# Four graphs in flight on TensorE: another order of turns and banks, the bank wait put last, the last store issued from ScalarE

## What was changed

The lists of turns of VectorE, ScalarE and TensorE are put in another order, and many products get another bank; the turns are the same ones. In nearly all steps of TensorE the waits for operands now stand ahead of `take`, so that the wait for the bank is the last one before the matmul. `u5` waits for its weights, and `adj` for the low part of adj, only at step 0; ScalarE's `weights` step loses one wait that another implies. The last of the five stores is issued by ScalarE and no longer by SyncE. The lists are shown here for the stretch in which graph 3 makes its last two steps; the others change in the same manner.

```diff
 TENSOR
-    adj_low:2.4 w34:1.4 turn:3.3@1 u5:1.4 u3:2.4@5 w4:2.4 w4_low:2.4 adj:3.3@0 adj_low:3.3 w5:2.4@2 back:1@7 w34:2.4
-    u5:2.4 u3:3.3@6 w4:3.3 w4_low:3.3 w5:3.3@3 attend_t0:0@0 w34:3.3 u5:3.3 back:2@5 turn2:1@7 attend_t1:0 column:1@7
-    turn:3.4@5 row:1@1 var:1@6 adj:3.4@7 adj_low:3.4 u3:3.4@6 turn2:2@0 w4:3.4 w4_low:3.4 w5:3.4@7 column:2@0 w34:3.4
-    u5:3.4 var:2@1 turn3:0@4 back_kept:3@0 hop3:0@5 back:3@2 hop3_low:0 row:2@0 out3:0@3 attend_t0:1@4 attend_t1:1
+    w34:1.4 turn:3.3@0 w5:1.4@4 u5:1.4 u3:2.4@5 w4:2.4 w4_low:2.4 adj:3.3@7 adj_low:3.3 w5:2.4@1 back:1@3 w34:2.4 u5:2.4
+    u3:3.3@3 w4:3.3 w4_low:3.3 w5:3.3@4 back:2@2 w34:3.3 u5:3.3 turn2:1@7 attend_t0:0@5 attend_t1:0 column:1@0
+    turn:3.4@7 var:1@2 adj:3.4@4 adj_low:3.4 turn2:2@6 row:1@5 u3:3.4@2 w4:3.4 w4_low:3.4 w5:3.4@7 column:2@3 w34:3.4
+    u5:3.4 turn3:0@4 row:2@3 var:2@0 back_kept:3@7 back:3@2 hop3:0@0 hop3_low:0 attend_t0:1@1 out3:0@2 attend_t1:1
...
+        results = [(g, k) for name, g, k in vector_turns if name == "result"]
...
-                for g, k in [(g, k) for name, g, k in vector_turns if name == "result"]:
+                for g, k in results[:-1]:
...
                 for name, g, k in scalar_turns:
                     steps[name](g, k)
 
+                g, k = results[-1]
+                act.wait_ge(result_set, at("result", g, k))
+                act.dma_start(out[g][:, k * P:(k + 1) * P], tiles(x3[g], k)).then_inc(out_stored[g], 16)
...
                 def turn_state(g, k):
+                    state_ready(pe, g, k)
                     out = take("turn", g, k, ht_lo_set, at("ht_lo", g, k))
-                    state_ready(pe, g, k)
                     turn(out, state[g], turned)
 
                 def adjacent(g, k):
 
-                    out = take("adj", g, k, m_lo_set, at("m_lo", g, k))[:, 0:N]
-                    pe.wait_ge(adj_t_lo_set, NT)
                     if k == 0:
                         pe.wait_ge(h1_hi_set, at("h1_hi", g))
+                        pe.wait_ge(adj_t_lo_set, NT)
                     else:
                         pe.wait_ge(ht_hi_set, at("ht_hi", g, k))
+                    out = take("adj", g, k, m_lo_set, at("m_lo", g, k))[:, 0:N]
                     hop_high(out, ht_hi[g], adj_tr_hi, adj_tr_lo, True)
...
                 def u5(g, k):
-                    pe.wait_ge(gate_u5_set, 1)
                     pe.wait_ge(rh_set, at("rh", g, k))
+                    if k == 0:
+                        pe.wait_ge(gate_u5_set, 1)
```

More of the change, by code:

```diff
@@ L48 @@
 VECTOR = """
[L49 to L63, removed]
+    stats0:0 adj_lo adj_t_lo:0.0 adj_t_lo:0.1 norm0:0 stats0:1 h0_lo:0 power0_lo:0.1 power0_lo:0.0 norm0:1 stats0:2
@@ new lines @@
+    h0_lo:1 bias_lo stats0:3 norm0:2 x1:0 stats1:0 norm0:3 x1:1 h0_lo:2 norm1:0 stats1:1 ht_lo:0.0 x1:2 gate_lo stats1:2
+    norm1:1 m_lo:0.0 h0_lo:3 ht_lo:1.0 norm1:2 rh:0.0 m_lo:1.0 kept:0.0 lift:0.0 state:0.0 ht_lo:2.0 rh:1.0 ht_lo:0.1
+    m_lo:0.1 m_lo:2.0 lift:1.0 kept:1.0 rh:0.1 state:1.0 rh:2.0 kept:0.1 lift:0.1 state:0.1 x1:3 stats1:3 ht_lo:1.1
+    ht_lo:0.2 kept:2.0 lift:2.0 state:2.0 m_lo:0.2 m_lo:1.1 norm1:3 rh:0.2 ht_lo:2.1 rh:1.1 ht_lo:3.0 kept:0.2 lift:0.2
+    m_lo:2.1 state:0.2 lift:1.1 ht_lo:0.3 kept:1.1 state:1.1 m_lo:3.0 m_lo:0.3 rh:2.1 ht_lo:1.2 kept:2.1 rh:0.3 rh:3.0
@@ new lines @@
+    lift:2.1 m_lo:1.2 state:2.1 lift:0.3 kept:0.3 rh:1.2 state:0.3 kept:3.0 ht_lo:2.2 lift:3.0 ht_lo:0.4 m_lo:2.2
+    state:3.0 lift:1.2 m_lo:0.4 kept:1.2 rh:2.2 state:1.2 ht_lo:3.1 rh:0.4 kept:2.2 ht_lo:1.3 lift:2.2 kept:0.4
+    state:2.2 m_lo:3.1 lift:0.4 state:0.4 m_lo:1.3 rh:3.1 ht_lo:2.3 x2:0 stats2:0 rh:1.3 var_eps2:0 kept:3.1 m_lo:2.3
+    lift:3.1 state:3.1 rh:2.3 kept:1.3 ht_lo:3.2 lift:1.3 state:1.3 kept:2.3 lift:2.3 m_lo:3.2 spread:0 square:0
+    state:2.3 ht_lo:1.4 rh:3.2 variance:0 ht_lo:2.4 m_lo:1.4 kept:3.2 lift:3.2 shift:0 state:3.2 rh:1.4 scores_t0:0
@@ L64 @@
+    m_lo:2.4 scores_t1:0 kept:1.4 ht_lo:3.3 lift:1.4 peak:0 state:1.4 nbias:0 rh:2.4 m_lo:3.3 x2:1 inv_t0:0 stats2:1
+    kept:2.4 var_eps2:1 lift:2.4 state:2.4 rh:3.3 values_t0:0 x2:2 inv_t1:0 stats2:2 values_t1:0 var_eps2:2 kept:3.3
+    lift:3.3 state:3.3 spread:1 square:1 x3:0 ht_lo:3.4 variance:1 stats3:0 var_eps3:0 shift:1 m_lo:3.4 scores_t0:1
+    rh:3.4 scores_t1:1 spread:2 h3_lo:0 peak:1 square:2 nbias:1 kept:3.4 lift:3.4 variance:2 inv_t0:1 x1_kept:3
     values_t0:1 x2:3 shift:2 stats2:3 inv_t1:1 var_eps2:3 values_t1:1 scores_t0:2 scores_t1:2 norm2_dve:3 peak:2 x3:1
@@ L66 @@
     x3:2 stats3:2 scores_t0:3 var_eps3:2 peak_t0:3 nbias_t0:3 scores_t1:3 peak_t1:3 norm3_dve:2 inv_t0:3 nbias_t1:3
-    values_t0:3 h3_lo:2 inv_t1:3 values_t1:3 x3:3 stats3:3 var_eps3:3 norm3_dve:3 h3_lo:3 result:2 result:0 result:1
+    values_t0:3 result:0 h3_lo:2 inv_t1:3 values_t1:3 x3:3 stats3:3 var_eps3:3 norm3_dve:3 result:1 h3_lo:3 result:2
     result:3.1 result:3.0
@@ L70 @@
 SCALAR = """
[L71 to L89, removed]
+    adj_hi adj_t_hi:0.0 adj_t_hi:0.1 h0_hi:0 power0_hi:0.1 power0_hi:0.0 h0_hi:1 h0_turned:0 hops0_b:0 bias_hi hops0_a:0
+    h0_turned:1 hops0:1 h0_hi:2 h0_turned:2 hops0:2 h1_hi:0 h0_turned:3 h0_hi:3 gate_hi state0:0 state_hi:0.0
@@ new lines @@
+    power1_copy:0 m_hi:0.0 h1_hi:1 state0:1 r_gate:0.0 state_hi:1.0 m_hi:1.0 h1_hi:2 z_gate:0.0 cand:0.0 r_gate:1.0
+    state_hi:0.1 state0:2 ht_hi:0.1 m_hi:2.0 state_hi:2.0 hops0:3 m_hi:0.1 z_gate:1.0 cand:1.0 r_gate:0.1 r_gate:2.0
+    z_gate:0.1 cand:0.1 z_gate:2.0 state_hi:1.1 ht_hi:1.1 state_hi:0.2 ht_hi:0.2 cand:2.0 m_hi:0.2 m_hi:1.1 ht_hi:2.1
+    r_gate:0.2 h1_hi:3 r_gate:1.1 state_hi:2.1 z_gate:0.2 cand:0.2 m_hi:2.1 z_gate:1.1 state0:3 state_hi:3.0 cand:1.1
+    state_hi:0.3 ht_hi:0.3 r_gate:2.1 m_hi:3.0 m_hi:0.3 state_hi:1.2 r_gate:3.0 z_gate:2.1 ht_hi:1.2 r_gate:0.3 cand:2.1
@@ new lines @@
+    m_hi:1.2 z_gate:0.3 cand:0.3 z_gate:3.0 r_gate:1.2 ht_hi:2.2 state_hi:2.2 cand:3.0 ht_hi:0.4 warm state_hi:0.4
+    z_gate:1.2 m_hi:2.2 cand:1.2 m_hi:0.4 r_gate:2.2 state_hi:3.1 ht_hi:3.1 r_gate:0.4 z_gate:2.2 state_hi:1.3 ht_hi:1.3
+    cand:2.2 z_gate:0.4 cand:0.4 m_hi:3.1 m_hi:1.3 r_gate:3.1 state_hi:2.3 ht_hi:2.3 r_gate:1.3 z_gate:3.1 m_hi:2.3
+    cand:3.1 minus_mean2:0 r_gate:2.3 z_gate:1.3 state_hi:3.2 ht_hi:3.2 cand:1.3 h2:0 z_gate:2.3 cand:2.3 m_hi:3.2
+    state_hi:1.4 ht_hi:1.4 r_gate:3.2 state_hi:2.4 ht_hi:2.4 m_hi:1.4 z_gate:3.2 cand:3.2 r_gate:1.4 raised_t0:0
@@ new lines @@
+    m_hi:2.4 raised_t1:0 z_gate:1.4 ht_hi:3.3 cand:1.4 leaky_t0:0 r_gate:2.4 state_hi:3.3 m_hi:3.3 weights_t0:0
+    z_gate:2.4 cand:2.4 minus_mean2:1 leaky_t1:0 r_gate:3.3 weights_t1:0 z_gate:3.3 cand:3.3 h2:1 minus_mean2:2 tanh:0
+    state_hi:3.4 ht_hi:3.4 minus_mean3:0 m_hi:3.4 h2:2 raised_t0:1 raised_t1:1 r_gate:3.4 h3_hi:0 leaky_t0:1 z_gate:3.4
+    cand:3.4 weights_t0:1 h3_turned:0 leaky_t1:1 weights_t1:1 raised_t0:2 raised_t1:2 hops3:0 leaky_t0:2 tanh:1
+    leaky_t1:2 h2:3 weights_t0:2 minus_mean3:1 weights_t1:2 q:0 h3_hi:1 tanh:2 h3_turned:1 raised_t0:3 raised_t1:3
@@ L90 @@
+    leaky_t0:3 hops3:1 weights_t0:3 leaky_t1:3 h3_hi:2 weights_t1:3 h3_turned:2 hops3:2 tanh:3 q:1 q:2 h3_hi:3
+    h3_turned:3 hops3:3 q:3
 """
 TENSOR = """
-    wake@0 turn_adj:0.1@2 turn_adj:0.0@3 power0:0.0@5 power0:0.1@2 power0_rest:0.1 power0_rest:0.0 hop0_a:0@2 turn0:0@3
-    hop0_a_low:0 hop0_b:0@1 turn0:1@6 hop0:1@0 hop0_low:1 out0:0@3 out0_hops:0 out0:1@2 out0_hops:1 turn0:2@5 hop0:2@4
-    hop0_low:2 out0:2@1 turn0:3@5 turn1:0@2 out0_hops:2 adj:0.0@2 power1@3 adj_low:0.0 hop0:3@1 u3:0.0@4 turn1:1@0
@@ L95 @@
[L95 to L104, removed]
@@ L105 @@
-    adj_low:2.3 w34:3.1 w4_low:1.3 w5:1.3@2 w5:3.1@6 u5:3.1 w34:1.3 u3:2.3@4 w4:2.3 w4_low:2.3 u5:1.3 w5:2.3@3
-    turn:3.2@7 w34:2.3 turn2:0@6 u5:2.3 adj:3.2@2 adj_low:3.2 u3:3.2@1 turn:1.4@7 column:0@4 w4:3.2 w4_low:3.2 adj:1.4@6
-    turn:2.4@3 adj_low:1.4 var:0@5 w34:3.2 w5:3.2@4 u5:3.2 row:0@1 u3:1.4@0 w4:1.4 w4_low:1.4 adj:2.4@7 w5:1.4@3
-    adj_low:2.4 w34:1.4 turn:3.3@1 u5:1.4 u3:2.4@5 w4:2.4 w4_low:2.4 adj:3.3@0 adj_low:3.3 w5:2.4@2 back:1@7 w34:2.4
-    u5:2.4 u3:3.3@6 w4:3.3 w4_low:3.3 w5:3.3@3 attend_t0:0@0 w34:3.3 u5:3.3 back:2@5 turn2:1@7 attend_t1:0 column:1@7
@@ L110 @@
-    turn:3.4@5 row:1@1 var:1@6 adj:3.4@7 adj_low:3.4 u3:3.4@6 turn2:2@0 w4:3.4 w4_low:3.4 w5:3.4@7 column:2@0 w34:3.4
-    u5:3.4 var:2@1 turn3:0@4 back_kept:3@0 hop3:0@5 back:3@2 hop3_low:0 row:2@0 out3:0@3 attend_t0:1@4 attend_t1:1
-    turn2:3@7 out3_hops:0 column:3@7 attend_t0:2@5 var:3@4 attend_t1:2 turn3:1@0 row:3@2 hop3:1@4 hop3_low:1 out3:1@1
-    out3_hops:1 out3_c:0 turn3:2@6 attend_t0:3@7 hop3:2@5 hop3_low:2 attend_t1:3 out3:2@6 out3_hops:2 out3_c:1 out3_c:2
-    turn3:3@2 hop3:3@0 hop3_low:3 out3:3.1@7 q3:3@5 q3_hops:3 out3:3.0@4 out3_hops:3 out3_c:3.1 out3_c:3.0
+    wake@0 turn_adj:0.0@4 turn_adj:0.1@6 power0:0.0@3 power0:0.1@4 power0_rest:0.1 power0_rest:0.0 turn0:0@6 hop0_a:0@7
@@ new lines @@
```

(55 more changed lines are left out.)

37 lines of the change are left out of this document (18 added, 19 removed).

## The program it belongs to

```python
h = relu(layernorm(x)); x = x + L0(h)   # adj and its Chebyshev power on h, three weights, relu
h = relu(layernorm(x)); x = x + L1(h)   # five gated steps, below
h = relu(layernorm(x)); x = x + L2(h)   # attention over 256 nodes, sigmoid
h = relu(layernorm(x)); x = x + L3(h)   # adj powers 1 to 3 on h, four weights
# one gated step of L1; in_matrix and out_matrix are both adj
m = adj @ h
u3 = h @ u3_w.T + u3_b
z = sigmoid([m, m] @ w3_w.T + w3_b + u3)
r = sigmoid([m, m] @ w4_w.T + w4_b + u3)
hv = tanh([m, m] @ w5_w.T + w5_b + (r * h @ u5_w.T + u5_b))
h = (1 - z) * h + z * hv
# attention: e = normalised (x @ a_i)[:, None] + (x @ a_j)[None, :], times adj, plus adj
# alpha = softmax(leaky(e), axis=1); h = sigmoid(alpha @ x)
```

## Baseline

| what | before |
|---|---|
| time, median of 3 | 112.52 us |
| profiled execution, its own time | 112.07 us |
| span of its slowest core (core 2) | 110.3 us |
| spans of the 8 cores | 108.3 to 110.3 us |
| PE, PEld busy | 95%, 90% |
| DVE, ACT, POOL busy | 75%, 69%, 43% |
| chain that ended last | PE 79%, DVE 6%, ACT 5%, POOL 4%, issue 3% |

### Its profile

One profiled execution on the slowest core, in us unless ns is written; L12 is line 12 of the kernel. 1 busy time (PEld: TensorE's weight loads), 2 busy tenths in 40 slices (PEclk: granted clock), 3 DMA queues, 4 the chain that ended last, 5 costly groups with the idle time before them and its releaser, 6 DMA issues.

```text
span 110.3 us, 2469 instructions; the slowest of 8 cores (108.3 to 110.3 us)
## 1 busy us (share of the span) xinstructions
...
## 2 busy tenths in 40 slices
...
## 3 DMA queue, kind: packets, MB, share of 16 engines
...
...
## 4 chain that ended last, share of the span: by engine, by line
PE 79%; DVE 6%; ACT 5%; POOL 4%; issue 3%; POOLq 0%; DVEq 0%
PE psum L809 13%; PE psum L827 8%; PE psum L832 8%; PE psum L828 8%; PE psum L802 7%; PE psum L816 6%; PE psum L988 6%; PE psum L822 6%; PE psum L842 4%; PE psum L1096 3%; PE psum L1042 2%; POOL rstd L365 2%; PE psum L1080 2%; PE psum L1089 2%; PE psum L1018 1%
## 5 line engine op out<-in xcount | busy, mean ns | idle before, releaser
L384 POOL TENSOR_TENSOR state_lo<-state,state_hi 128x256 fp32r<-128x256 f32 x20 | 15.1, 768 | 28.6 <-ACT state_hi L689 28.6
L827 PE MATMUL psum<-m_hi,gate_hi 128*128 128x256 f32 x60 | 19.6, 328 | 0.0
L832 PE MATMUL psum<-m_lo,gate_hi 128*128 128x256 f32 x60 | 17.1, 290 | 0.0
L828 PE MATMUL psum<-m_hi,gate_lo 128*128 128x256 f32 x60 | 17.0, 285 | 0.0
L365 POOL TENSOR_TENSOR rstd<-var_eps,minus_half 128x2 f32<-128x2 f32 x16 | 12.3, 774 | 9.8 <-DVE var_eps L446 9.3
L988 PE MATMUL psum<-rh,gate_u 128*128 128x256 f32 x40 | 12.0, 382 | 0.0
L827 PEld LDWEIGHTS psum<-m_hi,gate_hi 128*128 128x128 f32 x60 | 11.6, 194 | 0.3
L828 PEld LDWEIGHTS psum<-m_hi,gate_lo 128*128 128x128 f32 x60 | 11.7, 194 | 0.2
L832 PEld LDWEIGHTS psum<-m_lo,gate_hi 128*128 128x128 f32 x60 | 11.5, 193 | 0.0
L809 PE MATMUL psum<-adj_tr_hi,ht_hi 128*128 128x256 f32 x40 | 11.3, 305 | 0.0
L706 ACT ACTIVATE z_gate<-psum,gate_b 128x256 f32<-128x256 f32 x20 | 9.3, 473 | 2.2 <-PE psum L832 1.9
...
## 6 DMA issues: line engine op xcount, KB each, us to landing
...
```

The costliest lines, as they stand in the source:

```text
L384: pool.tensor_tensor(state_lo[g], state[g], state_hi[g].bitcast(F32), ALU.subtract).then_inc(state_lo_set, 1)
L827: pe.matmul(out, gate_hi[:, which, :], v_hi, start=start, stop=False, skip_group_check=True)
L828: return pe.matmul(out, gate_lo[:, which, :], v_hi, start=False, stop=False, skip_group_check=True)
L832: return pe.matmul(out, gate_hi[:, which, :], v_lo, start=False, stop=False, skip_group_check=True)
```

## On the chip

The edit saved 1.5% of the run time.

The changed kernel takes 110.47 us (median of 4 runs, 110.14 to 112.36) beside 112.59 us for the kernel before in the same runs: ratio 0.985, 95% interval 0.981 to 0.988. One part of the change is not named in its description above: the list of GpSimd's turns is new as well.

What follows compares the result with a forecast made beforehand. The prediction took TensorE, busy for 95% of the span, to bound the kernel. It summed 112.5 - 0.8 (clock) - 0.7 (idle time) - 0.2 (waits) - 0.1 (store) to 110.7 us, range 109.2 to 112.4 us.

Steps and rivals of the forecast that it cites:

- The clock: Fall to 0.50 at 82 to 84 us, behind a thin TensorE stretch; 1.3 us, 6 in 10 to vanish: 0.8 us.
- The idle time: TensorE's late stretches, 1.5 of 8 us idle, mostly 90 to 92 us; a better order takes perhaps half, 0.7 us.
- The waits: Many waits put in another order: estimated worth 0.2 us, as PE shows no idle time in the middle of the kernel.
- The store: Kernel's end: issuing the last store from ScalarE instead of SyncE is worth 0 to 0.1 us.
- The strongest way to the other side: Thin stretch only shifts; every core's clock falls while PE limits, twice as long: 113.3 us; slower by over 0.5%: 0.10.

## Afterwards

### Why the prediction came out nearly right, and which of its steps failed

The kernel went from 112.59 to 110.47 us, ratio 0.985 (0.981 to 0.988). 110.7 us was predicted, as a sum of four terms.

**The main cause is the new order of the turns of all four engines.** With the four lists alone the kernel took 110.63 us, ratio 0.987 (0.984 to 0.990). The changed waits alone gave 112.10 us (0.999, 0.997 to 1.002), and the store alone 112.06 us (1.000, 0.997 to 1.003).

**The clock: mechanism right, price wrong.** The prediction said that a stretch of gaps and narrow products brings the clock down to 0.50 (1.2 GHz), that this costs the slowest core 1.3 us, and that it vanishes 6 times in 10: 0.8 us. That the stretch brings the fall was shown with the order untouched: with eight more products of 256 columns in it, none of 72 cores fell, where 62 of 240 had in the kernel before. The new lists do the same by order (none of 32 cores in the kernel that has them alone). In the changed kernel one of 32 cores still fell, to 0.985, and ended at 110.6 us; its execution is the one of 112.36 us, which the ratio leaves out. The price per core was right: 110.15 us on average for fallen cores, 108.86 us for those at full clock (0.995 and up), 1.29 us. The step that failed is taking this for the price in the time. The time is that of the slowest of eight cores, and cores at full clock reach up to 109.9 us by themselves. With the eight products and without falls the slowest ended at 109.67 instead of 110.24 us, and the time fell from 112.02 to 111.58 us, ratio 0.995. Three of 47 executions of the kernel before had no fallen core, and they took 110.88, 111.01 and 111.92 us, 0.8 us below its median on average. The term is thus 0.6 to 0.8 us. That it came close to the predicted 0.8 is two errors meeting: the fall vanished nearly always and not 6 times in 10, at half to two thirds of the price.

The Trainium skill ("TensorE: Matmul & The Clock Gate", Part 1) says that a gate passes only part of the clock pulses, by how busy TensorE has been; the trace agrees, 0.50 just behind the thin stretch. Its advice ("Why this matters for your kernels") is to avoid idle gaps between bursts of products. Here the longest gap ahead of the fall was 0.43 us (core 2), and PE counted as busy for 1.62 of 2 us; the changed kernel has gaps there that are hardly smaller (1.70 of 2 us busy) and no fall, so on this kernel the gaps alone do not warn of it. Part 4 says that transposes do not count as busy in the same way; the stretch holds eight of them, but no run here tells transposes from other narrow products, nor these from the gaps.

**The idle time: this step failed.** The prediction took 0.7 us as half of the idle time of PE in the late stretches. On a core at full clock the idle time from 12 to 100 us was 2.02 us before and 1.99 us after. The gain is there all the same, 0.7 us from order on cores at full clock (108.83 to 108.15 us with the four lists alone), but in another place. The profiled executions show where (us; the first column over all eight cores, the second over those at full clock):

| kernel | start of the 65th product | from there to the end of the last product |
|---|---|---|
| before | 12.43 | 94.05 |
| the four new lists alone | 12.28 | 93.74 |
| the whole change | 11.94 | 93.42 |
| the changed waits alone | 12.28 | 94.15 to 94.60 |

About half of it is won in the first 12 us: there PE is idle for 0.9 to 1.1 us in the four kernels with the new list of TensorE and for 1.3 to 1.6 us in the five with the old one (means of the cores at full clock). The other 0.3 us is a better pace afterwards (94.05 to 93.74 us), in stretches that the profile calls busy. Which turns brought the pace was not isolated. Between the cores of one execution the start differs by up to 1.7 us. In the second column the cores of these kernels lie closer together (94.00 to 94.12 us before, 93.67 to 93.80 with the lists alone, 93.33 to 93.50 with the whole change), so small differences are to be read there.

**What the prediction did not see: GpSimd.** Its list is a part of the change, and the gain hangs on it. With the other three lists new and GpSimd's old, the kernel took 111.71 us (0.997); with only its 1.9 us turn for the last layer's weights put back in the changed kernel, 111.43 us (0.995). In both, TensorE stands for 0.9 to 1.0 us before one gate product, because `state_lo` stands behind that turn. In the kernel before, the same turn in the same place cost nothing: its TensorE shows no wait from 12 to 76 us at full clock.

**The waits: size about right, on the new lists only.** 0.2 us was estimated. From the four lists alone to the full change, cores at full clock go from 108.15 to 107.94 us, 0.2 us, which is within what single executions of one kernel differ by; the second column of the table gives 0.3 us, on all eight cores. On the old lists the waits gain about as much and lose it again: TensorE comes 0.47 us late to one product, as GpSimd's `rstd` ahead of it takes 1.24 us instead of 0.70, and on some cores 0.29 us late to another.

**The store: right.** 0 to 0.1 us was predicted, 0.0 measured. The issue on SyncE was free when the last result came, and on ScalarE it starts 0.03 us after the result. The Trainium skill ("Trainium Kernel Development and Optimization", Key Constraints) says that issuing from several engines only saves the sequencer's issue time; here none of it was in the way.

**The sum.** 0.6 to 0.8 us (clock), 0.7 us (order), 0.2 to 0.3 us (waits) and 0.0 us (store) make 1.5 to 1.8 us; the spans of the slowest cores fell by 1.7 us (110.24 to 108.53). The strongest way to the other side, that the new order moves the fall to another place, did not come.
